# Loads of a group's first tiles moved behind the stores and loads of q and k pieces

### Which function is being tuned?

```python
x = x + self_attention(layernorm(x), W_q, W_k, W_v, W_out)
x = x + cross_attention(layernorm(x), ctx, mask, Wq, bq, Wk, bk, Wv, bv, Wo, bo)
h = layernorm(x)
logits = h @ w_router.T
values, indices = top_k(logits, 2)
weights = softmax(values)
combine = sum(one_hot(indices, 8) * weights[..., None], axis=-2)
mixed = 0
for e in range(8):
    h1 = gelu(h @ w1[e].T + b1[e])
    mixed = mixed + combine[:, e:e+1] * (h1 @ w2[e].T + b2[e])
out = x + mixed
```

### What does the change do?

The call of begin_stage, which loads the first tiles of a new group, moves from between load_keys and store_parts to behind load_stacks. Nothing else is changed.

```diff
             load_keys(bb + 1)
-            if c + 1 in AFTER:
-                begin_stage(AFTER.index(c + 1))
             tile_step(t[1])
             store_parts(l)
...
             tile_step(t[2])
             tile_step(t[3])
             load_stacks(l)
+            if c + 1 in AFTER:
+                begin_stage(AFTER.index(c + 1))
             tile_step(t[4])
             if c == NB - 3:
                 zero_behind()
```

### What did one profiled run look like?

How to read it: one execution, slowest core, us unless ns; L and a number is a source line. 1 busy time by engine, 2 the same in 40 slices (tenths; PEclk the granted TensorE clock), 3 DMA queues, 4 the chain that set the end, 5 groups by cost and what they waited for, 6 DMA issues and landing times.

```text
span 759.1 us, 15584 instructions
## 1 busy us (share of the span) xinstructions
PE 630.1 (83%) x5411; PEld 460.9 (61%) x5411; DVE 538.6 (71%) x1197; ACT 407.5 (54%) x751; POOL 472.7 (62%) x618
## 2 busy tenths in 40 slices
PE   3485979999999998897988979898998888899940
PEld 2462426575765756465564648575756677899940
DVE  8474577888878887877878866868677463666528
ACT  1115555656576564554745574766566633455524
POOL 1110252767768687786876845767677777676655
PEclk9676889999999998899989999999999998999975
DMA  4456557586784964726436475747324395498328
GB/s 170 91 122 223 123 154 175 159 216 141 209 199 139 224 153 107 185 64 162 102 96 151 144 193 157 178 153 184 104 78 155 122 305 169 148 316 294 100 81 268
DMA packets 103918, 123.61 MB, mean 163 GB/s; under 512 B 10102, under 2 KB 79870, under 8 KB 103841
## 3 DMA queue, kind: packets, MB, share of 16 engines
q1 hardware_dynamic: 98432, 113.76, 54.1%
q0 software_dynamic: 4544, 8.47, 3.3%
q10 hardware_dynamic: 864, 0.39, 0.2%
HBM read 74.76 MB, written 48.35 MB: 162 GB/s over the span
## 4 chain that ended last, share of the span: by engine, by line
PE 47%; DVE 21%; issue 8%; POOL 7%; DMA 6%; ACT 6%; SPq 3%; ACTq 0%; DVEq 0%; POOLq 0%
PE small L645 9%; DVE max_a L1130 7%; PE small L577 6%; PE sums L496 6%; PE big L342 3%; DMA k_stack<-parts_dram 3%; PE big L482 3%; PE big L344 3%; PE big L343 3%; DVE fold_w L1378 2%; PE small L563 2%; DVE buffer L1201 2%; PE big L458 2%; POOL buffer L1571 1%; ACT key_or_y L760 1%
## 5 line engine op out<-in xcount | busy, mean ns | idle before, releaser
L1130 DVE TENSOR_REDUCE max_a<-big 128x4 f32<-128x1024 f32 x100 | 119.2, 1218 | 52.1 <-PE big L458 52.1
L851 ACT ACTIVATE probs<-big 128x1024 f32<-128x1024 f32 x112 | 108.5, 1031 | 63.8 <-PE big L482 63.6
L1579 POOL TENSOR_TENSOR buffer<-buffer,rec_b 128x1024 f32<-128x1024 f32 x32 | 60.9, 1905 | 65.7 <-DVE rec_b L1221 65.7
L1616 POOL DMA_INDIRECT xs_dram<-xn,slots x64 | 64.9, 1015 | 50.0 <-DVE slots L1290 35.4
L496 PE MATMUL sums<-probs,v_cols 128*32 128x256 f32 x1024 | 84.9, 405 | 3.4 <-DVE max_a L1130 3.1
L1571 POOL TENSOR_TENSOR buffer<-buffer,max_b 128x1024 f32<-128x1024 f32 x32 | 61.0, 1905 | 29.4 <-DVE max_b L1205 29.2
L577 PE MATMUL small<-buffer 128*128 128x128 f32 x512 | 62.9, 282 | 0.9 <-DVE buffer L1230 0.9
L577 PEld LDWEIGHTS small<-buffer 128*128 128x128 f32 x512 | 60.1, 196 | 4.1 <-issue 4.0
L645 PE MATMUL small<-setup_or_hidden 128*128 128x128 f32 x432 | 55.6, 283 | 3.0 <-ACT setup_or_hidden L913 1.1
L645 PEld LDWEIGHTS small<-setup_or_hidden 128*128 128x128 f32 x432 | 51.9, 197 | 5.9 <-ACT setup_or_hidden L913 3.4
L458 PE MATMUL big<-k_stack,q_stack 48*128 48x256 bf16 x400 | 41.4, 287 | 13.6 <-DMA k_stack<-parts_dram 11.1
(11 more groups left out here) (280 smaller groups left out, 1792.7 us busy)
## 6 DMA issues: line engine op xcount, KB each, us to landing
fold_gh<-w_dram SPq DMA_DIRECT2D x18, 512.0 KB
setup_or_hidden<-w SPq DMA_DIRECT2D x27, 322.0 KB
buffer<-a_all SPq DMA_DIRECT2D x16, 512.0 KB, 6.1
buffer<-u_all SPq DMA_DIRECT2D x16, 512.0 KB, 6.6
u_all<-buffer SPq DMA_DIRECT2D x30, 256.0 KB, 3.8
parts_dram<-parts SPq DMA_DIRECT2D x32, 192.0 KB, 2.4
q_stack<-parts_dram SPq DMA_DIRECT2D x32, 192.0 KB, 4.9
k_stack<-parts_dram SPq DMA_DIRECT2D x32, 192.0 KB, 5.6
```

Source lines behind the costliest of these rows:

```text
L851: eng.activation(probs[u % NPROB][:, :, :].rearrange("p h s -> p (h s)"), big.at("key", b, u)[:, :], ACT.Exp, scale=SCALE_A).then_inc(sem[ ...
L1130: eng.tensor_reduce(max_a[:, m, h0:h0 + 4].rearrange("p (a half) -> p half a", half=2), big.at("max", b, u)[:, :].rearrange("p (half a t) ...
L1579: eng.tensor_tensor(s_b[:, m, :, :], s_b[:, m, :, :], rec_b[:, m, :].unsqueeze(2).to_broadcast([P, NX, T2]), ALU.mult).then_inc(sem["p_b"], 1)
L1616: eng.indirect_dma_start(xs_dram, bass.IndirectOffsetOnAxis(ap=slots[:, b, at:at + 1], axis=0), xn3[b % 2][:, m, :], None, bounds_check=NE ...
```

### How long did it take before?

| what | before |
|---|---|
| time, median of 3 (lowest to highest) | 762.36 us (757.57 to 762.79) |
| the profiled execution's own time | 761.09 us |
| its span in the profile | 759.1 us |
| TensorE busy with matmuls | 630.1 us (83%) |
| VectorE busy | 538.6 us (71%) |
| GpSimd busy | 472.7 us (62%) |
| ScalarE busy | 407.5 us (54%) |
| mean granted TensorE clock | 0.917 |
| stacks (k_stack<-parts_dram, 192 KB), issue to landing, median | 5.6 us |
| a load of w2 into k_stack's space (322 KB), issue to landing, median | 3.8 us |

### Faster or slower?

The kernel now needs 0.68% more time.

| what | before | after |
|---|---|---|
| time, median of 20 runs (lowest to highest) | 760.06 us (755.69 to 762.79) | 765.06 us (760.76 to 768.18) |
| ratio to before, 95% interval | 1 | 1.0068 (1.005 to 1.0087) |
| the profiled execution's own time | 761.09 us | 763.56 us |
| its span | 759.1 us | 761.6 us |
| TensorE busy with matmuls | 630.1 us | 626.2 us |

The change costs 5.0 us. TensorE is busy for 4 us less and yet the kernel is longer, so the loss is waiting. The edit touches SyncE's program alone, and the order of its DMA issues differs at one place only, round 9.

The account below looks back on a forecast made before the run. The prediction took SyncE's in-order DMA issues to bound round 9, with TensorE waiting in order on tiles and stacks. 7 us lost and 2.7 gained made about 4.3 us longer: 766 us, range 760 to 772.

Parts of the forecast that it names:

- only round 9 changes: begin_stage also runs at 13 and 15, but no piece is left to store there, so the queue's order stays the same.
- the stores start about 5.9 us earlier: SyncE's queue, round 9: stores of pieces, before at 436.90 us behind tile 3, can start about 5.9 us earlier.
- the last stack's issue moves to about 442 us: SyncE's queue: the stacks' last issue moves from 447.86 to about 442 us and lands near 447.
- TensorE would stand about 7 us for tiles 0 and 1: At the tiles' transposes: tile 0 there at 447 to 449 us, tile 1 some 2.5 us later; about 7 us lost.
- a lower granted clock might add a little: After TensorE's idle time, a lower granted clock may lengthen the kernel a little; no size given.
- 2.7 gained: TensorE's 2.70 us wait for the last stack, until 453.06 us, goes because the stacks land near 447.
- the sum of 4.3 us: Whole kernel: 7 us lost at the tiles, 2.7 gained at the stack, about 4.3 us longer.
- The strongest way to the other side: Tiles land before their transposes matter; only the stack wait and slow matmuls behind it vanish: about 759 us.

### Why was the prediction right or wrong?

The kernel took 765.06 us in place of 760.06, 1.0068 times as long (1.005 to 1.0087). The main cause is that the loads of the first two tiles of the expert stage, issued behind the stores of the q and k pieces and the loads of their stacks, landed 5.97 and 2.29 us after TensorE stood ready to transpose them. With the same order of transfers, but the first three tiles worked on with data that lay in SBUF and tile 0's rows loaded to a place of their own, the loss was gone: 0.9954 of before (0.9924 to 0.9984). With three of the four tile loads put back in front of the stores it was gone too: 0.9997 (0.9976 to 1.0017).

Point by point:

- That only round 9 changes, since in rounds 13 and 15 there are no pieces left to store: so it is; the order of the queue's issues is the same in all other rounds.
- That the stores start about 5.9 us earlier and the last stack's issue moves to about 442 us: the stores moved from 436.90 to 429.75 us and the last stack from 447.86 to 438.00. TensorE was 1.4 us earlier in this execution (the last matmul of the round before at 439.76 against 441.12), so the moves are 5.8 and 8.5 us. The second is larger than forecast, as the first stack was issued 3.0 us behind the last store in place of 4.8. That this is because no tile load ran ahead of the stores is not shown: in a second profile of before, with the same loads ahead, it was 3.6.
- That TensorE would stand about 7 us for tiles 0 and 1: 8.26 us of idle time, less the 0.81 that stood there before, is 7.45. Mechanism and size held. Put back by those 1.4 us, tile 0's first issue (440.01) is at 441.4, inside the forecast 440 to 442.6, and its transposes (446.12) are at 447.5, inside 447 to 449. One term of it was too small: from the issue of a tile's weights to its transposes it took 5.0 and 5.3 us, where about 4 was put in. Tile 0's last DMA was issued 1.14 us behind its rows, and tile 1 came 3.0 us after tile 0, against 1.15 and 2.5 forecast.
- That a lower granted clock might add a little: from 446 to 453 us the granted clock was 0.50, and the part from tile 1's transposes to self-attention's output projection (L530) took 4.63 us in place of 2.99. Before had its own slow matmuls behind the stack wait (16 of them in 3.78 us in place of 2.05), so against that profile the two cancel.
- **The step that failed is the term "2.7 gained", the wait for the last stack that was to go.** TensorE's wait of 2.70 us for the last stack of q and k pieces was read from one execution and taken as part of the kernel. A second profile of the unchanged kernel, of an execution of 756.74 us, has no such wait, and its round 10 (from the first matmul of cross-attention's output in round 9 to that in round 10) lasted 39.3 us in place of 43.0. The first profile was of an execution of 761.09 us; one lies above the median and one below, so neither is shown to be the rule. The timed runs show no gain from moving the stacks earlier: with three tiles in front, whose profile has no stack wait either, they came out at 0.9997.
- That the sum of 4.3 us still met the measured 5.0 is in part luck. Between the first profile of before and that of after round 10 grew by 4.9 us, as the sum says, but the span by 2.5 only. Against the second profile of before round 10 grew by 8.6 us and the execution by 763.56 - 756.74 = 6.8. So about 2 us do not reach the end either way. Rounds 14 and 15 took 32.6 and 22.5 us in place of 34.0 and 23.4, for a cause that stays open, and against the first profile the kernel after was also 1.4 us ahead when the stretch began. The measured 5.0, a difference of medians, lies between 2.5 and 6.8. In what share before runs with the stack wait and without it was not measured.
- That 766 us came near 765.06 is luck in one more way: the forecast stood on a median of three executions, 762.36, and that of twenty is 760.06.

The strongest way to the other side, tiles that land before they matter, failed: tile 0 was issued at 440.01 us, 0.25 us after TensorE's last matmul ahead of its transposes had begun.

### What carries over to other kernels?

Two loads on one queue trade places, so ask of both when their reader wants them. With the order of the change and no tile late, as it was when the first three tiles were worked on with data in SBUF, the stacks had some 5 us to spare: the last was issued at 440.42 us, landed about 5 us later and was wanted at 451.18. The first tile had none. An order that serves the later need first costs what the earlier one loses. Here the three tiles that the next round needs belong in front: with two of them there the kernel took 1.0045 of before, with all three 0.9997. Only the fourth could go behind without loss, and that gained nothing. A wait of 2 to 3 us in a single profile is not yet a property of the kernel: where a sum hangs on it, a second profile of the same kernel is the cheapest test.

### What did the hardware show that was not expected?

Two executions of the same kernel on the same data differed by 4.3 us in span (759.1 and 754.8 us), and not by noise spread over all of it: 3.7 us of it are round 10, where in one of them a transfer came too late for its reader. In round 8 the second profile's windows show (us, busy times, granted clock, DMA share, GB/s)

```profile
387.00:396.00 9.00, 8.43 (x63) 6.27 (x64) 8.12 (x13) 4.95 (x6) 7.67 (x12) 1.00 0.09 30
```

where the first profile has a clock of 0.81 in the same stretch. GpSimd's scatter, for which the tile loads wait, began at 417.19 us in place of 419.16, and tile 0 was issued at 424.77 in place of 426.79. TensorE then lost most of its lead: the last matmul ahead of the tiles' transposes started at 440.67 and 441.12 us, only 0.45 apart. The queue's lead grew on its way, from 2.0 us at tile 0 over 2.7 at the first store to 4.7 at the last stack, and the stack wait did not arise. That the clock in round 8 sets this is read from these two profiles and was not tried by itself.
